# Row scatters placed tile by tile away from the diagonal steps, and expert weights loaded and split earlier, in a one-core decoder layer

**Profiler page.** The page is one execution under the profiler, slowest core; times in us unless marked ns, Lnnn a source line. Parts: engine busy times, 40 slices in busy tenths (PEclk is TensorE's granted clock), DMA queues, the critical chain, the costliest instruction groups (busy, mean ns, idle before and its releaser), DMA issues.

```text
span 1592.9 us, 23340 instructions
## 1 busy us (share of the span) xinstructions
PE 1317.2 (83%) x7084; PEld 943.7 (59%) x7085; DVE 814.1 (51%) x2742; ACT 627.6 (39%) x1307; POOL 379.3 (24%) x529
## 2 busy tenths in 40 slices
PE   3769998997978989787899797984279999999980
PEld 2445665665655566555566565553268888888860
DVE  2455564585765557665557565343643333333325
ACT  2105555443434535344454343530423333333324
POOL 5201133013143011214301312112312222222225
PEclk9759999898999989898999897976589999999995
DMA  5842237622134453032752212107411111111119
GB/s 178 190 88 38 37 97 170 114 39 49 21 100 142 87 99 55 28 54 90 167 113 42 48 21 47 28 1 252 152 49 48 53 48 52 50 50 53 46 45 308
DMA packets 84371, 133.29 MB, mean 84 GB/s; under 512 B 15360, under 2 KB 47104, under 8 KB 84128
## 3 DMA queue, kind: packets, MB, share of 16 engines
q1 hardware_dynamic: 65104, 83.87, 24.8%
q0 software_dynamic: 13440, 42.95, 7.9%
q10 hardware_dynamic: 5744, 5.43, 1.1%
HBM read 90.99 MB, written 43.07 MB: 84 GB/s over the span
## 4 chain that ended last, share of the span: by engine, by line
PE 66%; DVE 14%; DMA 6%; POOL 5%; issue 3%; ACT 2%; SPq 1%; ACTq 0%; DVEq 0%; POOLq 0%
PE ps L928 13%; PE ps L745 9%; PE ps L915 8%; PE ps L716 7%; PE ps L760 7%; PE ps L746 6%; PE ps L692 5%; POOL xs L513 3%; DVE nm L1099 2%; PE ps L826 2%; DMA scr_q<-stg 2%; DMA kas<-scr_k 2%; PE ps L936 2%; DVE own_block L1104 2%; PE ps L768 2%
## 5 line engine op out<-in xcount | busy, mean ns | idle before, releaser
L1002 ACT ACTIVATE pT<-ps 128x512 f32<-128x512 f32 (+3 forms) x768 | 359.2, 491 | 459.1 <-PE ps L746 452.1
L745 PE MATMUL ps<-qs,kas 97*128 97x512 f32 (+2 forms) x768 | 314.1, 414 | 24.7 <-DMA qs<-nmaxT 8.9
L1099 DVE TENSOR_REDUCE nm<-ps 128x1 f32<-128x512 f32 (+3 forms) x256 | 227.3, 888 | 167.2 <-PE ps L716 166.3
L746 PE MATMUL ps<-qs,kbs 96*128 96x512 f32 (+2 forms) x768 | 276.9, 365 | 0.0
L745 PEld LDWEIGHTS ps<-qs,kas 97*128 97x128 f32 x768 | 153.8, 200 | 179.8 <-ACT pT L1002 66.5
L716 PE MATMUL ps<-kas,qs 96*128 96x512 f32 (+2 forms) x768 | 226.6, 386 | 21.7 <-DMA kas<-scr_k 13.0
L760 PE MATMUL ps<-pT,vaug 128*17 128x512 f32 (+3 forms) x1536 | 168.4, 512 | 58.4 <-POOL pT L521 58.4
L521 POOL TENSOR_SCALAR_AFFINE_SELECT pT<-pT 128x512 f32<-128x512 f32 x128 | 81.7, 640 | 491.5 <-ACT pT L1002 491.2
L716 PEld LDWEIGHTS ps<-kas,qs 96*128 96x128 f32 x768 | 146.0, 209 | 69.8 <-DVE nm L1104 32.5
L1104 DVE CUSTOM_DVE_ANT_0 own_block<-ps,tri_q 128x128 f32<-128x128 f32 x512 | 134.1, 283 | 55.9 <-PE ps L716 55.9
L746 PEld LDWEIGHTS ps<-qs,kbs 96*128 96x128 f32 x768 | 156.1, 203 | 8.0
(11 more groups left out here) (192 smaller groups left out, 1797.5 us busy)
## 6 DMA issues: line engine op xcount, KB each, us to landing
xb<-xs SPq DMA_DIRECT2D x72, 129.0 KB, 2.1
scr_q<-stg POOLq DMA_DIRECT2D x16, 512.0 KB, 5.3
scr_k<-stg POOLq DMA_DIRECT2D x16, 512.0 KB, 3.3
qs<-scr_r SPq DMA_DIRECT2D x32, 256.0 KB, 5.3
kas<-scr_r SPq DMA_DIRECT2D x32, 256.0 KB, 6.8
qs<-scr_q SPq DMA_DIRECT2D x64, 128.0 KB, 5.8
kas<-scr_k SPq DMA_DIRECT2D x64, 128.0 KB, 6.4
kbs<-scr_k SPq DMA_DIRECT2D x64, 128.0 KB, 3.6
```

The lines of the kernel that those rows point to most:

```text
L745: pe.matmul(o, kas[:, g % 2, h, j * P:(j + 1) * P], qs[:, g % 2, h, w0:q1], start=True, stop=False)
L746: pe.matmul(o, kbs[:, h, j * P:(j + 1) * P], qs[0:KROWS, g % 2, h, w0:q1], start=False, stop=True).then_inc(s_s2, 1)
L1002: act.activation(pT[:, s % 2, h, 0:q1 - q0], ps[:, BANK[("s2", b, g * N_S2 + k)], q0 - w0:q1 - w0], ACT.Exp, scale=ATT_SCALE).then_inc(s_e ...
L1099: dve.tensor_reduce(nm[:, 0, k:k + 1], both[:, 0:i * P], AX.X, ALU.max)
```

**Timings so far.**

| what | before |
|---|---|
| median of 3 runs | 1598.63 us (1597.36 to 1603.57) |
| profiled execution, own time / span | 1594.83 / 1592.9 us |
| TensorE (PE) busy | 1317.2 us, 83% |
| VectorE (DVE) busy | 814.1 us, 51% |
| ScalarE (ACT) busy | 627.6 us, 39% |
| GpSimd (POOL) busy | 379.3 us, 24% |
| mean granted TensorE clock | 0.896 |
| chain that ended last | PE 66%, DVE 14%, DMA 6%, POOL 5%, issue 3% |
| line 513 (the scatters) in that chain | 3% |

**Computes.**

```python
# 1: causal latent attention, 16 heads of 16, with one shared rotary part of 32
c_kv = x @ W_kv_down
k, v = c_kv @ W_k_up, c_kv @ W_v_up
s = (q @ k.T per head + rotary(x @ W_q_rope) @ rotary(c_kv @ W_k_rope).T) / sqrt(48)
x = LN(x + softmax(causal(s)) @ v @ W_o)
# 2: cross attention, one head, 77 context rows, masked
x = LN(x + softmax(mask(q2 @ k2.T / 16)) @ v2)
# 3: mixture of 8 experts, each token uses its best 2
probs = softmax(x @ Wr.T); topw, topi = top_k(probs, 2); topw /= topw.sum()
h = silu(x @ w1[e]) * (x @ w3[e]);  y[e] = h @ w2[e]      # 256 -> 512 -> 256
x = LN(x + sum over the two experts of gate * y[e])
```

**Change tried.** The scatters leave the piece `r3g` and become pieces of their own, `sct`, one per tile (two indirect DMAs each), placed at units 17 to 32 of head group 1 (first half) and of head group 2 (second half) of the next sequence, inside steps 4 to 7. For the last sequence the first half's scatters stand right after the attention and the second half's at the end of its border. The loads of the weights `w1` and `w3` of experts 0, 1, 4 and 5 are issued after the scores of the last but one head group, the other four after the last; seven of the eight loads of `w2` are issued after the cross attention of the last half border. The 16 high copies are put in three places of that border on ScalarE, 11 of the 16 low subtractions in three places on VectorE, and 5 stay behind the block list. TensorE waits once for all low parts, and no longer in each block. Arithmetic and bytes are the same.

```diff
--- before.py
+++ after.py
@@ -84,6 +84,34 @@
             ("r3d", b, hf), ("r3e", b, hf), ("r3f", b, hf), ("r3g", b, hf)]
 
 
+def scatters(b, hf):
+
+    return [("sct", b, hf * HT + t) for t in range(HT)]
+
+
+
+W_ORDER = [(e, k) for e in (0, 1, 4, 5, 2, 3, 6, 7) for k in range(2)]
+
+HIGHS_AFTER = {("o2", 3): 6, ("c1", 3): 5, ("c3", 1): 5}
+LOWS_AFTER = {("no1", 3): 4, ("c3r", 1): 2, ("no2", 3): 5}
+N_LOWS = sum(LOWS_AFTER.values())
+assert sum(HIGHS_AFTER.values()) == 2 * E
+
+
+def with_weights(pieces):
+
+    out, n_high, n_low = [], 0, 0
+    for q in pieces:
+        out.append(q)
+        for _ in range(HIGHS_AFTER.get((q[0], q[2]), 0)):
+            out.append(("wh", 0, n_high))
+            n_high += 1
+        for _ in range(LOWS_AFTER.get((q[0], q[2]), 0)):
+            out.append(("wl", 0, n_low))
+            n_low += 1
+    return out
+
+
 def projections_half(b, h):
 
     return [("x", b, (0, h)), ("x", b, (1, h)), ("qr", b, h), ("ckv", b, h), ("q", b, (0, h)), ("qrh", b, h), ("q", b, (1, h)),
@@ -100,12 +128,14 @@
 for b_ in range(B):
     if b_ > 0:
         spread(EXTRAS[b_], border_half(b_ - 1, 0) + border_half(b_ - 1, 1), 0, 112)
+        for hf_ in range(2):
+            spread(EXTRAS[b_], scatters(b_ - 1, hf_), (hf_ + 1) * N_S2 + 17, (hf_ + 1) * N_S2 + 33)
     if b_ < B - 1:
         spread(EXTRAS[b_], projections_half(b_ + 1, 0) + projections_half(b_ + 1, 1), 2 * N_S2 + 2, 3 * N_S2 - 3)
     else:
         spread(EXTRAS[b_], border_half(b_, 0), 3 * N_S2 + 23, 4 * N_S2)
 BEFORE = projections_half(0, 0) + projections_half(0, 1)
-AFTER = border_half(B - 1, 1)
+AFTER = scatters(B - 1, 0) + with_weights(border_half(B - 1, 1)) + scatters(B - 1, 1)
 
 
 TAKEN_BY = {"o1": "dve", "o2": "dve", "o3": "dve", "c1": "act", "c2": "dve", "c3": "act", "c4": "dve", "r1": "act", "r2": "dve",
@@ -502,17 +532,17 @@
                         pool.tensor_scalar(ve[:, k, two], mv[:, k, two, 1], EPS, None, ALU.add).then_inc(s_ve, 1)
                         pool.wait_ge(s_ve, LN[q])
                         pool.tensor_tensor(rstd[:, k, two], ve[:, k, two], nhalf[:, 0:2], ALU.pow).then_inc(s_pow, 1)
-                    elif kind == "r3g":
-                        m = halves_before(b, n)
-                        pool.wait_ge(s_meta, 2 * (m + 1))
-                        pool.wait_ge(s_x2b, m + 1)
-                        pool.wait_ge(s_slot, 2 * (m + 1))
-                        hold(m)
-                        for t in range(HT):
-                            for k, rows in enumerate((x2, x2b)):
-                                pool.indirect_dma_start(
-                                    out=xs[:, :], out_offset=bass.IndirectOffsetOnAxis(slots[:, k, t:t + 1], 0),
-                                    in_=rows[:, t, :], in_offset=None).then_inc(s_sc, 16)
+                    elif kind == "sct":
+                        m, t = halves_before(b, n // HT), n % HT
+                        if t == 0:
+                            pool.wait_ge(s_meta, 2 * (m + 1))
+                            pool.wait_ge(s_x2b, m + 1)
+                            pool.wait_ge(s_slot, 2 * (m + 1))
+                            hold(m)
+                        for k, rows in enumerate((x2, x2b)):
+                            pool.indirect_dma_start(
+                                out=xs[:, :], out_offset=bass.IndirectOffsetOnAxis(slots[:, k, t:t + 1], 0),
+                                in_=rows[:, t, :], in_offset=None).then_inc(s_sc, 16)
 
                 def cut(b, g, u):
                     if DIAG[u]:
@@ -604,6 +634,16 @@
                 def max_rows(b, g):
                     sp.wait_ge(s_s1r, (group_no(b, g) + 1) * N_S1)
                     sp.dma_start(qs[KROWS:KROWS + 1, g % 2, :, :].bitcast(F32), nmaxT[:, :].bitcast(F32)).then_inc(s_mx, 16)
+
+                def load_w13(experts):
+                    for e in experts:
+                        for k, w in enumerate((w1, w3)):
+                            sp.dma_start(w13l[:, e, k, :, :].bitcast(F32), w[e].rearrange("(c p) f -> p c f", p=P)
+                                         ).then_inc(s_wst[2 * e + k], 16)
+
+                def load_w2(experts):
+                    for e in experts:
+                        sp.dma_start(w2s[:, e, :, :], w2[e].rearrange("(c p) d -> p c d", p=P)).then_inc(s_w2, 16)
 
                 for h in range(2):
                     load_set(0, 0, h)
@@ -633,22 +673,22 @@
                             load_set(*nxt2, 0)
                         if nxt:
                             max_rows(*nxt)
+                        if not nxt:
+                            sp.wait_ge(s_pc_by["dve"], TAKEN[("c4", B - 1, 1)])
+                            load_rows(B - 1, 1)
                         sp.wait_ge(s_s2, group_no(b, g) * N_S2 + N_S2)
                         if nxt:
                             load_klow(*nxt, 1)
                         if nxt2:
                             load_set(*nxt2, 1)
-
-                for e in range(E):
-                    for k, w in enumerate((w1, w3)):
-                        sp.dma_start(w13l[:, e, k, :, :].bitcast(F32), w[e].rearrange("(c p) f -> p c f", p=P)
-                                     ).then_inc(s_wst[2 * e + k], 16)
-                    if e == 0:
-                        sp.wait_ge(s_pc_by["dve"], TAKEN[("c4", B - 1, 1)])
-                        load_rows(B - 1, 1)
+                        elif nxt:
+                            load_w13((0, 1, 4, 5))
+
+                load_w13((2, 3, 6, 7))
+                sp.wait_ge(s_pc_by["dve"], TAKEN[("c4", B - 1, 3)])
+                load_w2((5, 6, 7, 0, 2, 3, 4))
                 sp.wait_ge(s_pc, READY[("r2", B - 1, 1)])
-                for e in range(E):
-                    sp.dma_start(w2s[:, e, :, :], w2[e].rearrange("(c p) d -> p c d", p=P)).then_inc(s_w2, 16)
+                load_w2((1,))
 
                 sp.wait_ge(s_took, 1)
                 for e in range(E):
@@ -920,7 +960,6 @@
                     e = expert(n)
                     if not last(n):
                         turn_rows(n + 1, (d + 1) % DEEP, uses + (d + 1) // DEEP)
-                    pe.wait_ge(s_wsl, 2 * e + 2)
                     pe.wait_ge(s_xl, n + 1)
                     for bank, part, done in ((2, 0, s_h1), (4, 1, s_h3)):
                         terms = [(a, w, c) for c in range(2) for a, w in ((xbh, w13h), (xbl, w13h), (xbh, w13l))]
@@ -936,6 +975,7 @@
                         ins = pe.transpose(ps[:, 6, c * P:(c + 1) * P], hid[:, p, c * P:(c + 1) * P], idf[:, :])
                     ins.then_inc(s_ht, 1)
 
+                pe.wait_ge(s_wsl, 2 * E)
                 turn_rows(0, 0, 0)
                 over_blocks(pe, block_steps)
                 y_block(NB - 1, 1, expert(NB - 1))
@@ -987,6 +1027,10 @@
                         act.activation(px[:, :, :], sc[:, :, :], ACT.Exp, scale=X_SCALE).then_inc(s_xe, 1)
                     elif kind == "c3":
                         copied(pxT[:, :, :], o[0:NS, :].rearrange("p (t n) -> p t n", t=HT))
+                    elif kind == "wh":
+                        e, k = W_ORDER[n]
+                        act.wait_ge(s_wst[2 * e + k], 16)
+                        act.activation(w13h[:, e, k, :, :], w13l[:, e, k, :, :].bitcast(F32), ACT.Copy).then_inc(s_wsh, 1)
                     elif kind == "r2s":
                         act.wait_ge(s_le, halves_before(b, n) + 1)
                         act.activation(lg[:, 1, :, :], lg[:, 0, :, :], ACT.Exp).then_inc(s_lex, 1)
@@ -1025,15 +1069,8 @@
                                 heads_out(s - 1)
                 heads_out(len(STEPS) - 1)
 
-                def split(n):
-                    act.wait_ge(s_wst[n], 16)
-                    act.activation(w13h[:, n // 2, n % 2, :, :], w13l[:, n // 2, n % 2, :, :].bitcast(F32),
-                                   ACT.Copy).then_inc(s_wsh, 1)
-
                 for q in AFTER:
                     piece(q)
-                for n in range(2 * E):
-                    split(n)
 
                 def high(n, p):
                     act.wait_ge(s_xt, n + 1)
@@ -1115,8 +1152,19 @@
                 def lane(j):
                     return sl[:, j, :].rearrange("p (t o) -> p t o", o=1)
 
+                def weight_low(n):
+                    e, k = W_ORDER[n]
+                    dve.wait_ge(s_wsh, n + 1)
+                    dve.tensor_tensor(w13l[:, e, k, :, :], w13l[:, e, k, :, :].bitcast(F32), w13h[:, e, k, :, :].bitcast(F32),
+                                      ALU.subtract).then_inc(s_wsl, 1)
+
                 def piece(q):
                     kind, b, n = q
+                    if kind in ("sct", "wh"):
+                        return
+                    if kind == "wl":
+                        weight_low(n)
+                        return
                     taken_by_dve = s_pc_by["dve"]
                     o = psum_of(q) if kind in TAKEN_BY else None
                     if kind in TAKEN_BY and TAKEN_BY[kind] == "dve":
```

(7 more changed lines are left out.)

**Estimate beforehand.** The prediction took TensorE to set the attention's pace, except where it waits for GpSimd's scatters. It summed 58 (waits) + 10 (clock) - 10 (waits for VectorE) + 2 (tail) = 60 us, from 1598.6 to about 1539 us, range 1526 to 1560 us.

**Effect.** Run time went down by 5.2%.

The kernel after took 1516.47 us (median of four executions; three lie between 1512.50 and 1517.07 us, one at 5085.85 us is in no comparison and nothing here explains it) against 1597.99 us before: ratio 0.948, 95% interval 0.944 to 0.952. That is 81.5 us less, where 60 were forecast. The profiled executions differ by 77.8 us of span, 1592.9 against 1515.1; the profiled execution of before, 1594.83 us, was 3.2 us under its median, and that of after, 1517.07 us, 0.6 us above.

A forecast was written before the change was run, and what follows sets the result against it.

The forecast's parts named there:

- The waits: TensorE before the product with the values, seven times behind GpSimd's eight scatters: nearly all of 58.4 us gone.
- The clock: Granted clock 0.68 for 9 us behind a stall: about 3 us slower cycles, 1.5 us taken, some 10 us over seven.
- VectorE's catching up: Router pieces and maxima lose the pauses for catching up; some gain returns as waits for VectorE, 10 us taken off.
- The tail: Subtractions end earlier, last eight scatters still hold the fetch: 3 to 4 us gained, border copies and subtractions may cost 1 to 2.
- The feared other side: Scatters hold up other GpSimd pieces, splits stretch the border's chain: about 1610 us; chance 0.02 for slower by over 0.5%.

The follow-up runs named there:

- the weights' part alone: The kernel after with the eight scatters back in one burst in `r3g`, weights as after: 1593.51 us, ratio to before 0.995 (0.993 to 0.997).

**Why the prediction was right in its direction and short in its size.**

**Main cause.** The kernel became 81.5 us faster because GpSimd no longer issues eight scatters, 10.6 us in a row, while a diagonal block waits for its cut. With the scatters moved and everything else as before, the kernel took 1521.94 us, which is 77.5 us less than before's 1599.45 us in the same series. When GpSimd was held at the old places for 10.6 us by other work, with the scatters still moved, the time went back to 1589.89 us (ratio to before 0.998, interval 0.995 to 1.001). In both, GpSimd's wait for the slots stood in front of the cut as well; with the same waits there and GpSimd held for 3.76 us only, the kernel took 1533.27 us, so that wait can carry only a small part.

**The waits, forecast 58 us: right.** TensorE's wait for the cut fell from 58.4 us to 0.5 us. The forecast read this wait from one line of the waits' view and counted it in full, and that held, since VectorE and ScalarE were nearly idle in the same stalls (VectorE was busy 4.6 of the 58.4 us).

**The clock, forecast 10 us: half of what it was.** TensorE's busy time fell by 19.6 us with the same products. The forecast took 0.68 of full clock over the 9 us behind one stall, found 3 us of it, and then halved that to 1.5 us without any row that said so; unhalved, seven stalls make 20 us. This is the first of the two failed terms. That 20 us meets 19.6 so closely is partly luck: the last of the seven stalls has no dense work of TensorE behind it (between the attention and the first expert product its busy time was 27.7 us before and 27.6 us after), and with GpSimd held as long by other work, and the same waits, busy time rose by 12.5 us only, from 1297.6 to 1310.1 us. With the scatters of the kernel after put back in bursts it rose by 21.1 us, from 1297.6 to 1318.7 us. So the price varied between 12 and 21 us, at either end above the 10 us forecast.

**VectorE's catching up, forecast as 10 us lost: 3 us.** Inside the attention TensorE's waits for VectorE rose from 62.1 to 64.9 us, and all its idle time other than the wait for the cut from 123.0 to 126.1 us. So the loss was there, but a third of what was charged; this is the second failed term. The step that failed is the thought that VectorE caught up in the stalls: in 6.6 us of one stall it did nothing at all, because it waited for TensorE's products as everyone did. The forecast had itself said that nothing else advances in a stall, and then charged for the opposite.

**The tail, forecast 2 us net: 3.4 us.** Between the last product of the attention and the first expert product 74.1 us became 70.7 us. As forecast, the last eight scatters still hold the fetch of the rows: the subtractions in front of the expert blocks shrank from 18.25 to 5.76 us, and that gives little. Only 1.4 us of it is what the forecast named, VectorE no longer subtracting when the first rows arrive: from the fetch to the first expert product it took 5.3 us before and 3.9 us after. The larger part, 1.9 us, it did not foresee: from the first of the last scatters to the fetch it took 17.5 us before and 15.6 us after, since four of the eight took 1.97 us of GpSimd under the subtractions before, and two after. That the sum came out near 3 to 4 us is luck in part. The splits inside the last border cost nothing: from the end of the attention to the first of the last scatters it was 1141.79 - 1090.50 = 51.3 us before and 1068.93 - 1017.68 = 51.3 us after. The expert blocks behind it gave 1.6 us more, 428.3 us before against 426.7 us after, which the forecast had at nothing. With the weights' part alone the kernel took 1593.51 us, ratio 0.995, and both gains were there.

**The sum.** In the profiled executions, 57.9 us of waits, 18.0 us of TensorE's busy time in the attention, less 3.1 us of other idle time there, 3.4 us in the tail and 1.6 us in the expert blocks make the 77.8 us between the spans; the medians differ by 81.5 us, and the 3.7 us between the two are in which executions were profiled. The forecast of 1539 us and the range down to 1526 us were too slow mainly by two terms: the halved clock, some 10 us, and the payback, 7 us. With both as measured, 58 + 20 - 3 + 2 = 77 us, it would have said 1522 us. The feared other side, GpSimd pieces held up by the moved scatters, did not show as a wait of TensorE for GpSimd, of which 0.5 us is left.

**What to carry to other kernels.**

Look for a short operation that gates the bound engine and shares an in-order queue with long independent work: move or split the long work so that none of it stands in front of the gate. Here the gate had some 2 us of slack on average before TensorE felt it: pairs of scatters that held GpSimd 2.5 us between two cuts were as good as a place with no cut, while GpSimd held for 3.76 us in a row cost 16.8 us over seven places (1533.27 against 1516.47 us). And where a table of busy times by stretch shows all engines idle together, count the stall in full, add the slow clock behind it as the rows show it, and take off a payback only for work that the rows show to have run in the stall.

**What the runs showed of the hardware.**

- The cost of a stall isn't linear in the time GpSimd is held. Held 3.76, 7.59 and 10.6 us at seven places, the kernel lost 16.8, 56.2 and 73.4 us (1533.27, 1572.65 and 1589.89 us less 1516.47 us; by the ratios to before of each series 21, 56 and 81 us). Most of the bend is a slack in front of the wait, 2 us per place on average: the waits themselves were 12.8, 39.1 and 59.9 us. Part is the granted clock, which stayed at 1.00 behind a wait of 0.38 us and was 0.81 behind one of 4.21 us.
- The clock's share of a run varied: TensorE's busy time was 1321.5 us with stalls from 7.59 us of holding and 1310.1 us with those from 10.6 us, one profiled execution each. What moves it by some 10 us stays open.
- A scatter took 0.96 us of GpSimd, and up to 1.97 us while VectorE subtracted the weights' parts. In the kernel before, 1.97 us was reached under the long run of subtractions; in the kernel after, the same instruction in the row right behind them was at 0.96 us again:

```profile
1077.60 1.97 POOL L543 DMA_INDIRECT xs<-x2b,slots  x1 [0.30 <-issue]
1079.87 0.96 POOL L543 DMA_INDIRECT xs<-x,slots  x1 [0.30 <-issue]
```

  The subtractions ended at 1072.97 + 5.76 = 1078.7 us. With all 16 subtractions in that place the last four scatters took 1.97 us each, with 5 of them only two did. The Trainium skill, "GPSIMD Engine Reference", section "8. Key points", says that GpSimd shares its SBUF interfaces with VectorE and contends with instructions that have two SBUF inputs, as these subtractions have; the trace agrees with that and gives it a size of up to twice. It isn't a slower pace while both run: the scatter from 1077.60 us lay under a subtraction for its first 1.1 us only. Rather each such scatter ends a fixed time behind the end of the subtraction in which it began. A subtraction took 1.22 us and they started 1.13 us apart (5.76 - 1.22 = 4.54 us for four of them), so they ended at 1074.2, 1076.5 and 1078.7 us, and the scatters that began in them, at 1073.36, 1075.33 and 1077.60 us, ended at 1075.02, 1077.30 and 1079.57 us, 0.8 us later each time. This is worked out from the profile's rows; no run was made to separate it from other causes.
